# One-core kernel of four chained layers: a power of e on GpSimd, a residual added off TensorE, and a new order of the router's work

## The diff under test

Five things are altered. The exponential of softplus becomes a power of e on GpSimd, ahead of the memsets of the blank pages. VectorE does pair 0's choice and slots before pair 1's moments of the second normalization; GpSimd does pair 1's root and affine factors after the first scatter of pair 0, where it did them before any. TensorE makes three low halves ahead of pair 1's logits, and ScalarE does one high and one low split ahead of pair 1's style. In the tail, for pairs 0 and 1, GpSimd adds x and the experts' results, and VectorE adds the adapter's output to that sum; TensorE's matmuls with the identity for this residual are left out. `bn_aggr` signals another semaphore.

```diff
 # GpSimd
+            g.memset(euler[:, :], float(np.e)).then_inc(S("euler"), 1)
...
+            g.tensor_tensor(gam_t[:, 1, :], euler[:, :], gam_t[:, 1, :], ALU.pow).then_inc(S("gam_exp"), 1)
             g.memset(blank[:, :, 0:P], 0).then_inc(S("blank"), 1)
...
-                if n2 is not None:
+                if n2 is not None and s < NP - 1:
                     reciprocal_root(2, n2, n2)
                     style_affine(n2)
...
-            scatter(0, 1)
+            scatter(0, 0)
+            scatter_more(0, 0, 1)
+            reciprocal_root(2, 1, 1)
+            style_affine(1)
+            scatter_more(0, 1, 2)
             reciprocal_root(1, 2, 2)
...
+            for n in range(2):
+                two = slice(2 * n, 2 * n + 2)
+                pool.wait_ge(S("both"), n + 1)
+                pool.wait_ge(S("x1b"), 2)
+                g.tensor_tensor(r[:, two, :], both[:, two, :], x1[:, two, :], ALU.add).then_inc(S("x2"), 1)
 # ScalarE
-                act.wait_ge(S("gam_abs"), 1)
-                a.activation(gam_t[:, 1, :], gam_t[:, 1, :], ACT.Exp, scale=-1.0).then_inc(S("gam_exp"), 1)
...
             split_low(0, 1)
+            split_high(4)
+            split_low(1, 2)
             block2_style(1)
-            split_high(4)
+            split_low(2, 3)
             row_high(1)
-            split_low(1, 4)
+            split_low(3, 4)
             split_high(5)
             gates(1)
             block2_norm(2)
...
-                    ins = a.activation(xhat[:, b, :], pair(4 + g)[:, b % 2, :], ACT.Identity, bias=r3_b[:, b:b + 1], scale=rstd[:, 3, b:b + 1])
+                    ins = a.activation(xhat[:, b, :], r[:, b, :], ACT.Identity, bias=r3_b[:, b:b + 1], scale=rstd[:, 3, b:b + 1])
 # TensorE
             block1_step(3, (1,))
+            low_halves(1, 4)
             route_logits(1)
-            low_halves(1, 6)
+            low_halves(4, 6)
             route_places(1)
...
-            first_part_turned(0, False)
-            first_part(0, False)
-            for n in (1, 2, 3):
+            for n in range(NP):
                 first_part_turned(n, False)
-                first_part(n, False)
+                if n >= 2:
+                    first_part(n, False)
...
-                    ins = mm(pair(4 + n)[:, b, :], h3[:, 2 * n + b, :], adapt[:, 2 * n + b, :], start=False, stop=b == 1)
+                    ins = mm(pair(4 + n)[:, b, :], h3[:, 2 * n + b, :], adapt[:, 2 * n + b, :], start=n < 2, stop=n < 2 or b == 1)
...
-            block3_straight(0)
...
-            block3_straight(1)
 # VectorE
-                    done(v.scalar_tensor_tensor(gam_t[:, 1, :], gam_t[:, 0, :], -1.0, gam_t[:, 0, :], ALU.mult, ALU.max), "gam_abs")
+                    done(v.scalar_tensor_tensor(gam_t[:, 1, :], gam_t[:, 0, :], -1.0, gam_t[:, 0, :], ALU.mult, ALU.min), "gam_abs")
...
-                    done(v.bn_aggr(mv[:, which, b, :], stats[:, which, b, :]), f"mv{which}")
+                    kept(v.bn_aggr(mv[:, which, b, :], stats[:, which, b, :]), f"mv{which}")
...
-                if n2 is not None:
+                if n2 is not None and s < NP - 1:
                     block2_moments(n2)
...
             route_rest(0)
+            block2_moments(1)
             block1_update(2)
             block1_update(3)
             route_choose(1)
...
-                moments(3, n, lambda b: pair(4 + n)[:, b % 2, :], EPS3)
+                if n < 2:
+                    two = slice(2 * n, 2 * n + 2)
+                    dve.wait_ge(S("x2"), n + 1)
+                    kept(v.tensor_tensor(r[:, two, :], pair(4 + n), r[:, two, :], ALU.add), "r3")
+                    own("r3", n + 1)
+                moments(3, n, lambda b: r[:, b, :] if n < 2 else pair(4 + n)[:, b % 2, :], EPS3)
```

More of the change, by code:

```diff
@@ L145, in program @@
         rowbase = sb("rowbase", [P, 1])
+        euler = sb("euler", [P, B])
         ones8, minus_half = sb("ones8", [P, 8]), sb("minus_half", [P, 2])
@@ L371, in _ @@
             pool.wait_ge(S("gam_abs"), 1)
+            pool.wait_ge(S("euler"), 1)
+            g.tensor_tensor(gam_t[:, 1, :], euler[:, :], gam_t[:, 1, :], ALU.pow).then_inc(S("gam_exp"), 1)
             g.memset(blank[:, :, 0:P], 0).then_inc(S("blank"), 1)
```

## The program it belongs to

```python
# layer 0: an expert picked per sequence, then a layer norm
h = gelu(x @ Wi[e] + bi[e]);  o = h @ Wo[e] + bo[e];  x = layernorm(o + x) * g[e] + be[e]
# layer 1: finite differences along both axes, scaled by dt, then max(., 0)
x = maximum(x + dt * (-gradv(A * x) + 0.5 * gradvv(B * x)), 0)
# layer 2: two normalizations, a style, a router that picks 2 of 8 experts per token
h = layernorm(x) * ln_g + ln_b
h = (h - mean_t(h)) * rsqrt(var_t(h) + 1e-8) * (softplus(gamma) + 1e-8) + beta
probs = softmax(h @ router);  gates, idx = top_k(probs, 2);  gates /= gates.sum()
x = x + sum over the 2 experts of gate * (relu(h @ W1[e] + b1[e]) @ W2[e] + b2[e])
# layer 3: an adapter picked per sequence, a residual and a layer norm
u = gelu(x @ dW.T + db);  u = u @ We[d].T + be[d] + emb[d]
x = layernorm(u @ uW.T + ub + x) * g3 + b3
```

## Baseline

| what | before |
|---|---|
| median of 3 runs (lowest, highest) | 138.62 us (138.32, 138.66) |
| profiled execution's own time | 138.32 us |
| its span in the profile | 136.5 us |
| mean granted TensorE clock | 0.975 |
| busy: PE / DVE / ACT / POOL | 116.5 / 89.4 / 69.3 / 73.7 us |
| table loads of ACT between 19 and 25 us | 3, of 1.28 us each |
| the 16 scatters to the paged buffer | 45.58 to 71.34 us |
| first read of the pages issued | 72.67 us |
| first expert matmul | 76.34 us |
| last instruction of VectorE in the tail ends | 133.68 us |

### Its profile

How to read it: one execution, slowest core, us unless ns; L and a number is a source line. 1 busy time by engine, 2 the same in 40 slices (tenths; PEclk the granted TensorE clock), 3 DMA queues, 4 the chain that set the end, 5 groups by cost and what they waited for, 6 DMA issues and landing times.

```text
span 136.5 us, 3212 instructions
## 1 busy us (share of the span) xinstructions
PE 116.5 (85%) x1071; PEld 89.8 (66%) x1071; DVE 89.4 (66%) x347; ACT 69.3 (51%) x154; POOL 73.7 (54%) x108
## 2 busy tenths in 40 slices
PE   4999889699989988799679979999999989979900
PEld 4878889698968433354123778899999967846500
DVE  1451547869778978787841388888878863243591
ACT  3006449769888597896300156656655551025600
POOL 3008683838772597767770007487788786002280
PEclk9999999999999999999995999999999999999995
DMA  1999999999980123011112699401110110460014
GB/s 42 324 394 333 365 412 393 408 409 369 239 137 7 35 59 119 20 55 43 57 40 40 133 102 162 121 38 43 47 54 38 42 59 38 128 199 5 0 38 115
DMA packets 23457, 19.33 MB, mean 142 GB/s; under 512 B 11329, under 2 KB 20578, under 8 KB 23442
## 3 DMA queue, kind: packets, MB, share of 16 engines
q1 hardware_dynamic: 17362, 15.26, 38.8%
q10 hardware_dynamic: 4832, 1.30, 5.4%
q0 software_dynamic: 1248, 2.57, 5.3%
HBM read 12.99 MB, written 4.63 MB: 129 GB/s over the span
## 4 chain that ended last, share of the span: by engine, by line
PE 29%; DVE 22%; POOL 11%; issue 10%; SPq 10%; DMA 10%; ACT 3%; DVEq 1%; POOLq 0%
PE bank L671 28%; DVE sb_tX L1334 7%; DVE sb_hlo L1339 6%; DMA sb_dt<-in_condB_dt 5%; POOL sb_rstd L343 4%; DMA sb_gb<-returned 3%; SPq L283 3%; SPq L285 3%; SPq L288 2%; POOL paged L404 2%; DMA returned<-sb_w,sb_page_ends 2%; POOL sb_tX L384 2%; SPq L278 1%; POOL paged L430 1%; DVE sb_stats L1107 1%
## 5 line engine op out<-in xcount | busy, mean ns | idle before, releaser
L453 POOL DMA_INDIRECT returned<-sb_w,sb_page_ends x23 | 25.6, 1114 | 18.6 <-ACT sb_w L624 13.1
L618 ACT ACTIVATE sb_hhi<-sb_tX 128x512 f16<-128x512 f32 x23 | 14.5, 631 | 22.7 <-DVE sb_tX L1334 22.6
L1334 DVE SCALAR_TENSOR_TENSOR sb_tX<-bank,sb_side 128x512 f32<-128x512 f32 x23 | 15.9, 692 | 9.7 <-PE bank L671 8.8
L343 POOL TENSOR_TENSOR sb_rstd<-sb_veps,sb_minus_half 128x2 f32<-128x2 f32 x16 | 11.5, 716 | 17.9 <-DVE sb_veps L1114 17.7
L671 PE MATMUL bank<-sb_w_high,sb_hhi 128*128 x92 | 16.8, 221 | 3.1 <-DVE sb_hlo L1339 3.1
L671 PE MATMUL bank<-sb_page_room,sb_w_high 128*128 128x128 f16 x184 | 17.7, 219 | 0.0
L671 PE MATMUL bank<-sb_wraw,sb_ident_split 128*128 128x512 f32 x32 | 16.8, 606 | 0.3 <-ACT sb_w_low L578 0.2
L671 PE MATMUL bank<-sb_w_high,sb_hlo 128*128 x92 | 16.6, 219 | 0.0
L671 PE MATMUL bank<-sb_w_low,sb_hhi 128*128 x92 | 16.6, 219 | 0.0
L671 PE MATMUL bank<-sb_page_room,sb_w_low 128*128 128x128 f16 x92 | 16.5, 219 | 0.0
L1339 DVE SCALAR_TENSOR_TENSOR sb_hlo<-sb_tX,sb_hhi 128x512 f16<-128x512 f32 x23 | 15.7, 682 | 0.1
(11 more groups left out here) (195 smaller groups left out, 261.8 us busy)
## 6 DMA issues: line engine op xcount, KB each, us to landing
sb_w<-in_layer_weights SPq DMA_DIRECT2D x8, 514.0 KB, 6.4
sb_wraw<-in_expert_weights SPq DMA_DIRECT2D x8, 512.0 KB, 10.3
sb_gb<-in_layer_rows SPq DMA_DIRECT2D x8, 192.0 KB, 7.0
paged<-sb_page_room SPq DMA_DIRECT2D x1, 1495.0 KB, 19.8
sb_x_tok<-in_x SPq DMA_DIRECT2D x4, 128.0 KB, 4.3
sb_gb<-returned SPq DMA_DIRECT2D x2, 256.0 KB, 4.6
out<-sb_f SPq DMA_DIRECT2D x4, 128.0 KB, 1.9
returned<-sb_w,sb_page_ends POOLq DMA_INDIRECT x23
```

Source lines behind the costliest of these rows:

```text
L343: g.tensor_tensor(rstd[:, which, two], veps[:, which, two], minus_half[:, :], ALU.pow).then_inc(S(f"rstd{which}"), 1)
L453: g.indirect_dma_start(returned, bass.IndirectOffsetOnAxis(ap=page_ends[:, j, 0:1], axis=0), yrow[:, j, :], None).then_inc(S("returned"), 16)
L618: a.activation(hhi[:, j % DEEP, :, :], hid[:, j % DEEP, :, :], ACT.Relu).then_inc(S("hhi"), 1)
L1334: done(v.scalar_tensor_tensor(hid[:, j % DEEP, :, :], up_ps[j % DEEP][:, :].rearrange("p (c n) -> p c n", c=C), 1.0 / SPLIT, bias.unsqueez ...
```

## Expected

The chain from pair 0's slots through the 16 scatters to the page reads was taken to set the end, later pairs hanging on GpSimd's, ScalarE's and VectorE's order. 138.6 + 2.3 - 0.4 = 140.5 us, within 138.0 to 141.8.

## Timing with the edit

Slower: a run takes 6.8% more time than it did.

| what | after |
|---|---|
| median (lowest, highest) | 147.93 us (147.62, 149.88), 5 runs |
| kernel before on the same chip | 138.66 us (138.32, 140.28), 5 runs |
| ratio to the kernel before | 1.0679, 95% interval 1.0651 to 1.0707 |
| profiled execution's own time / its span | 148.54 us / 146.7 us |
| mean granted TensorE clock | 0.93 |

Executions of one kernel differ in TensorE's granted clock, in the traces by whether it falls in the tail, and where that splits a kernel's times the text says so.

The account below looks back on a forecast made before the run.

Parts of the forecast that it names:

- the router's term: Router, through pairs 2 and 3: the last of the 16 scatters comes 2.3 us later, early gain included.
- the early and the tail's term: Early part: 0.7 us gained; tail: about 0.4 us of VectorE's 0.83 us wait for TensorE at pair 2 goes.
- The first scatter: Pair 0 in the router: its first scatter moves from 45.58 only to about 44.7 us, still waiting for TensorE's finite differences.
- Pair 1's style: Router: pair 1's root starts after a 1.2 us scatter, root and affine take 1.6; style at about 47.6, not 42.06 us.
- ScalarE's queue behind the style: Router: behind the 0.88 us style stand about 3 us of work; pair 2's normalization starts near 51.8, not 49.23 us.
- The power of e: Early: 1.28 us table load and 1.14 us TensorE wait go; power takes a root's 0.73 us; 0.7 us gained.
- The other outcome that the forecast named: Scatters: GpSimd alone binds, root and affine fit its waits, about 137.3 us; faster by over 0.3% had chance 0.22.

## Review

### Why the prediction missed by 7.4 us

The forecast was 140.5 us: 0.7 us gained early, 2.3 us lost at the last scatter with that gain in it, 0.4 us gained in the tail. The direction was right, and the mechanism named, pair 1's root behind pair 0's first scatter, is the largest cause. The sum missed by 7.4 us: the router's term was far too small, the early and the tail's term had the wrong sign, and a load of GpSimd's code and two falls of TensorE's clock were not in it.

**Main cause: the router's new order, about 6.9 us of the 10.2 by which the profiled execution grew.** From the last step of layer 0 to the last of the 16 scatters it took 39.65 us, for 32.78 before; with the old order put back and the power and the tail kept, 33.03 us, and in the one execution of that kernel with a mean clock of 0.99 the whole took 138.56 us against 138.29 before. The forecast had 3.0 us for it (2.3 + 0.7). Step by step:

- *The first scatter was to come 0.9 us earlier.* It came 2.65 us later. VectorE's choice of experts for pair 0 did start earlier, and its slots were done 0.36 us sooner after layer 0; but GpSimd then stood for 3.28 us instead of 0.95, since a piece of its code was loaded only after its wait for the slots had ended. With 16 small memsets more at the start of GpSimd's program, the load came at 37 us, the gap was 0.95 us again, and the kernel took 144.0 us. In the three other profiled kernels with the change's order the gap was 3.16 to 3.34 us, with a load in it each time. In the Trainium skill, "Runtime: NRT & Kernel Launch", section "Instruction fetch mechanics", the engine fetches the next block of code while it executes the current one, and the crossing is mostly hidden. In the kernel before nothing waited for the load; with the change the trace does not agree, as the crossing cost 2.33 us.
- *Pair 1's style (ScalarE's scaling, which its logits need) was to run at 47.6 us, as root and affine factors take 1.6 us behind a scatter of 1.2 us.* Those lengths held, but started 3.5 us later: the style ran at 51.18 us.
- *ScalarE's queue behind the style was to start pair 2's normalization about 4.2 us after it.* It started 4.52 us after it, near the forecast partly by luck: 0.66 us of this is the low clock's, as with TensorE kept busy the distance was 3.86 us.
- *TensorE was reckoned at its full clock.* It had nothing to do for 4.95 us before the logits, and its granted clock was 0.50, its 1.2 GHz level, from 52 to 56 us. With this time filled by matmuls whose results nothing reads it stayed at 1.00, and the 16 scatters took 27.66 us from first to last instead of 29.70: 2.0 us for the fall. The low halves put ahead of the logits were done at 47.15 us, too early to bridge the wait.
- *What is left is the late style itself.* From the first to the last of the 16 scatters it took 4.90 us longer than before; without the clock's 2.0 it is 2.9 us. With the root alone put back ahead of the first scatter this stretch took 24.95 us, as before (24.80), and the clock stayed at 1.00, so both go with the root's place. In sum: -0.36 for the slots, 2.33 for the code, 2.0 for the clock and 2.9 for pair 1's late style and what stands behind it, 6.9 us.
- *As a cross-check,* with GpSimd's order alone put back (the root ahead of the first scatter) it took 35.62 us from the last step of layer 0 to the last scatter: 4.0 of the 6.9 us went, the clock's fall with them. The other 2.8 us lie ahead of the first scatter: the root then waits for moments that come after the slots, and the scatter for the root. A load of GpSimd's code falls there too, and how much of the 2.8 us is its part stays open.

**The tail: 0.4 us were to be gained, 2.6 us were lost.** The left-out matmuls were taken for pure cost. They also kept TensorE at work while the returned rows were on their way: without them it was idle for 1.42 us before pair 0's turn (0.44 before the change), the clock fell to 0.50 in the busiest part of the tail, and matmuls of 0.71 us took 1.22. With matmuls of the same size back in their places, their results unused and the new steps of GpSimd and VectorE kept, the clock stayed at 1.00, the tail took 14.05 us instead of 16.69, and the kernel 145.6 us. In the execution with GpSimd's order put back the clock happened to be kept without them, and the tail took 13.47 us, 0.6 us less than before: in this one trace the forecast gain is there, but only at that clock. The Trainium skill, "TensorE: Matmul & The Clock Gate", section "What's actually happening", says that the throttled state is the default and that activity releases it; both falls here agree, as each came behind idle time (4.95 and 1.42 us).

**The power of e: 0.7 us were to be gained early, 0.7 us were lost in the profiled execution.** TensorE's wait for the gelu went as forecast (1.14 to 0.21 us). But the power was put at a root's 0.73 us and takes 1.65 us on 8 columns, and it stands ahead of the bias add that the first sum of layer 0 waits for; that sum started 1.23 us later, and the last step of layer 0 0.68 us later. Not all of this is the power's, as the first weights came 0.87 us later in this execution. In the six other profiled executions with the power, with the weights at most 0.4 us later, the sum still waited for GpSimd and started 0.9 to 1.3 us later than before, and the last step of layer 0 came 0.06 to 1.9 us later. So the size of the loss stays open; a gain was seen in none of them.

**The other outcome that the forecast named, 137.3 us,** held that GpSimd alone binds the scatters and that root and affine factors fit into its waits. Its waits grew instead: to 3.06 us before pair 2's root (none before), and to 1.21 us before pair 1's first scatter (0.93 before).

### What to carry to other kernels

Before moving work behind a wait, look at what its consumers' engines will do meanwhile: an engine in order passes the delay on to all that stands behind, and TensorE may come back from it at half its clock. A matmul that only fills time can be worth its place, so a term for "TensorE does less" needs a look at where it will then stand idle. And where a wait ends on a critical step, look in the DMA view for an instruction load just behind it: some harmless instructions earlier in the program can move it.

### What the runs showed of the hardware

- An instruction load of 0.01 MB right behind a wait cost GpSimd 2.33 us; the position of 16 instructions decided whether it lay on the critical path. That the queue is GpSimd's follows from this: only GpSimd's program was changed, and the fourth load of the queue moved from 46 to 37 us. In the kernel before this load came at 41 us, while GpSimd had to wait anyway, and cost nothing.
- The power on GpSimd takes 0.69 to 0.81 us for 128x2 and 1.65 us for 128x8 elements.
- In the five traces with the new tail unfilled TensorE was idle for 1.28 to 1.62 us before pair 0's turn. The clock fell to 0.50 behind it in four of them, also at 1.28 us, and was kept in one, at 1.29 us; what decides was not settled by these runs. With the old tail or the filling the idle time was 0.44 to 0.63 us, and the clock was kept in all three traces.
